# An audio-tower kernel: each pair's routing finished one step earlier, and early row tiles between the last two scatters

**Trace summary.** The page is one execution under the profiler, slowest core; times in us unless marked ns, Lnnn a source line. Parts: engine busy times, 40 slices in busy tenths (PEclk is TensorE's granted clock), DMA queues, the critical chain, the costliest instruction groups (busy, mean ns, idle before and its releaser), DMA issues.

```text
span 193.1 us, 5509 instructions
## 1 busy us (share of the span) xinstructions
PE 170.6 (88%) x1942; PEld 143.5 (74%) x1943; DVE 128.6 (67%) x464; ACT 86.8 (45%) x181; POOL 90.0 (47%) x132
## 2 busy tenths in 40 slices
PE   7899988999999999999999998999996889898200
PEld 3459766997997997997996997986755689788200
DVE  0175289569879748739829938768999979786200
ACT  3063474761822822722732731721535488794000
POOL 8234293013147146137128128132168677777780
PEclk9999999999999999999999999999999999999955
DMA  5999999901802911811002002001633677672210
GB/s 154 318 384 381 427 386 285 305 27 25 304 23 75 313 38 55 298 60 55 0 0 82 0 0 82 3 27 58 179 125 98 181 243 216 205 213 89 83 49 0
DMA packets 22555, 28.24 MB, mean 146 GB/s; under 512 B 2239, under 2 KB 20487, under 8 KB 22280
## 3 DMA queue, kind: packets, MB, share of 16 engines
q1 hardware_dynamic: 19896, 21.65, 35.8%
q0 software_dynamic: 2640, 6.34, 8.8%
HBM read 20.59 MB, written 8.31 MB: 150 GB/s over the span
## 4 chain that ended last, share of the span: by engine, by line
PE 61%; DVE 16%; DMA 9%; issue 4%; POOL 3%; SPq 2%; ACT 1%; POOLq 1%; DVEq 0%; ACTq 0%
PE ps L934 37%; PE ps L891 9%; DMA xb<-in_x_dram 3%; PE ps L1116 3%; DMA xb<-sorted_rows 3%; PE ps L972 3%; POOL out_dram L404 3%; DMA out_dram<-xb,token 3%; PE ps L1086 2%; PE ps L990 2%; DVE xb L857 2%; PE ps L868 2%; DVE wproj_lo L818 1%; DVE xT_lo L849 1%; DVE att L596 1%
## 5 line engine op out<-in xcount | busy, mean ns | idle before, releaser
L374 POOL DMA_INDIRECT sorted_rows<-row,pos x24 | 24.8, 1035 | 40.9 <-DVE pos L651 25.3
L404 POOL DMA_INDIRECT out_dram<-xb,token x31 | 30.2, 974 | 9.7 <-issue 6.4
L934 PE MATMUL ps<-wqkg_hi,xT_hi 128*128 128x264 f32 (+1 forms) x96 | 28.6, 298 | 0.4 <-DVE xT_lo L815 0.4
L934 PE MATMUL ps<-wqkg_lo,xT_hi 128*128 128x264 f32 (+1 forms) x96 | 27.1, 282 | 0.0
L934 PE MATMUL ps<-wqkg_hi,xT_lo 128*128 128x264 f32 (+1 forms) x96 | 27.1, 282 | 0.0
L388 POOL TENSOR_TENSOR hb<-h,bias_bc 128x256 f32<-128x256 f32 x24 | 16.9, 740 | 19.7 <-DVE row L616 12.2
L934 PE MATMUL ps<-wexp_hi,xT_hi 128*128 x62 | 20.1, 324 | 2.6 <-DVE xb L857 2.2
L934 PEld LDWEIGHTS ps<-wqkg_hi,xT_hi 128*128 128x128 f32 x96 | 18.1, 188 | 3.0 <-issue 3.0
L545 ACT ACTIVATE sxn<-xb 128x256 f32<-128x256 f32 x31 | 18.4, 595 | 4.0 <-DMA xb<-sorted_rows 3.9
L891 PE MATMUL ps<-xb,filt 128*32 128x256 f32 x320 | 19.5, 382 | 0.6 <-DMA xb<-in_x_dram 0.6
L934 PEld LDWEIGHTS ps<-wqkg_lo,xT_hi 128*128 128x128 f32 x96 | 18.1, 189 | 0.0
(11 more groups left out here) (160 smaller groups left out, 425.0 us busy)
## 6 DMA issues: line engine op xcount, KB each, us to landing
xb<-in_x_dram SPq DMA_DIRECT2D x16, 640.0 KB, 7.0
xb<-sorted_rows SPq DMA_DIRECT2D x31, 129.5 KB, 2.8
xb<-in_x_dram SPq DMA_DIRECT2D x8, 256.0 KB, 4.6
wexp<-in_wexpT_dram SPq DMA_DIRECT2D x2, 1024.0 KB, 10.3
sorted_rows<-zero_row SPq DMA_DIRECT2D x1, 1036.0 KB, 13.2
wqkg<-in_wqkgT_dram SPq DMA_DIRECT2D x2, 388.0 KB, 3.4
out_dram<-xb,token POOLq DMA_INDIRECT x31, 2.9
sorted_rows<-row,pos POOLq DMA_INDIRECT x24
```

The lines of the kernel that those rows point to most:

```text
L374: pool.indirect_dma_start(sorted_rows, bass.IndirectOffsetOnAxis(ap=pos[a][:, t:t + 1], axis=0), row[a][:, t, :], None, bounds_check=E * R ...
L404: pool.indirect_dma_start(out_rows, bass.IndirectOffsetOnAxis(ap=token[u][:, 0:1], axis=0), y[u], None, bounds_check=NTOK - 1, oob_is_err= ...
L934: ins = nc.tensor.matmul(o, lhsT[l](k), rhs[r](k), start=i == 0, stop=i == len(terms) - 1)
```

**Starting point.**

| | before |
|---|---|
| time, median of 3 runs | 195.74 us (195.35 to 196.02) |
| profiled execution, its own time | 195.36 us |
| profiled execution, span of the core | 193.1 us, granted TensorE clock 0.975 |
| busy share: TensorE, VectorE, ScalarE, GpSimd | 88%, 67%, 45%, 47% |
| chain of waits that ended last: TensorE, VectorE, DMA | 61%, 16%, 9% |
| output issues (line 404), 31 of them | 30.2 us busy, 974 ns each |
| scatter issues (line 374), 24 of them | 24.8 us busy, 1035 ns each |

**Computes.**

```python
h = two_levels_of_a_low_pass_wavelet(x)           # 8 taps, stride 2, twice: 16 x 192 x 256
z = layernorm(h)                                  # no scale, no shift
q, k, v = relu(z @ qkv_weight.T)                  # 32 heads of 8 channels
vk   = einsum("bnhe,bnhd->bhed", [v, 1], k)       # linear attention, over the 192 tokens of a sequence
vk_q = einsum("bhed,bnhd->bnhe", vk, q)
h = h + (vk_q[..., :8] / (vk_q[..., 8:] + 1e-15)) @ proj_weight.T + proj_bias
z = layernorm(h)
chosen = argmax(z @ gate_w.T)                     # one of 8 experts for each token
out = h + z + z @ expert_w[chosen].T              # in the reference's own order: h + (z + expert(z))
```

**Patch.**

- The places of a pair, the running expert counts, the shift of its second normalization and its scatter move from two steps behind into the step directly behind; the ninth drain step is gone.
- Within a step, TensorE now does keys and values, the projection, then the products of keys and values, then the queries; PSUM banks are exchanged to fit. VectorE does the residual and the choice of expert before the next pair's low part and the division, and the second statistics, places and shift also before them.
- In the last step row tiles 0 to 3 are sent out on GpSimd ahead of the last pair's scatter and tiles 4 and 5 behind it; ScalarE, VectorE and TensorE interleave these tiles with the last pair's projection. Filler products (`warm_up`) are placed anew.
- The plan counts in rows instead of tiles, and works on the first and last rows' jumps in one instruction; it takes fewer instructions.

The core of the diff (`...` marks what is left out; `flipped`, `normal`, `turned_hi`, `turned_lo` and `out_rows_of` are the parts of the old `tile` as functions):

```diff
--- before.py
+++ after.py
...
+AHEAD = 6
+FLOWN = 4
 GATE = 2 * C
@@ -49,7 +51,7 @@
 CONSTS = {}
 _at = 0
 for _name, _width in (("ident", P), ("mask", HALVES + HALVES // HD), ("tie", 3 * E), ("ids", 2 * 3), ("start", E), ("before", P),
...
         proj_ps, flip_ps, mean_ps = ps[:, 0:3, :], ps[:, 3:5, 0:TT * P], ps[:, 5:7, :].rearrange("p a b -> p (a b)")
         attended = ps[:, 5:7, 0:TT * KC * NUM].rearrange("p r (i e) -> p r i e", e=NUM)
-        kv_banks = ((b3, b4), (b5, b2), (b6, b7))
-        first_conv, first_flips = (b0, b1, b2), (b5, b6, b7)
-        turned, product = (b3, b4), (b5[:, 0:C], b6[:, 0:C])
-        rank_early, rank_late = b1[:, RANK:RANK + TT * E], b7[:, 0:TT * E]
...
-                if old and prev:
-
-                    pool.wait_ge(S["onehot_ready"], s - 1)
-                    if not (isinstance(s, int) and s < 3):
-                        pool.wait_ge(S["rank_done"], s - 2)
-                    nc.gpsimd.tensor_tensor(seen_part[0][:, :], seen[a][:, :], onehot[a][:, 0:E], ALU.add).then_inc(S["seen_parts"], 1)
-                    nc.gpsimd.tensor_tensor(seen_part[1][:, :], onehot[a][:, E:2 * E], onehot[a][:, 2 * E:], ALU.add).then_inc(S["seen_parts"], 1)
-                    pool.wait_ge(S["seen_parts"], 2 * (s - 1))
-                    nc.gpsimd.tensor_tensor(seen[n][:, :], seen_part[0][:, :], seen_part[1][:, :], ALU.add).then_inc(S["seen_ready"], 1)
-                    pool.wait_ge(S["seen_ready"], s - 1)
...
-                if old:
-
-                    pool.wait_ge(S["pos_ready"], s - 1)
-                    pool.wait_ge(S["shift2_ready"], s - 1)
-                    pool.wait_ge(S["id_ready"], s - 1)
-                    pool.nop(nofuse=True)
-                    for t in range(TT):
-                        pool.indirect_dma_start(sorted_rows, bass.IndirectOffsetOnAxis(ap=pos[a][:, t:t + 1], axis=0),
-                                                row[a][:, t, :], None, bounds_check=E * REGION - 1, oob_is_err=False
-                                                ).then_inc(scattered[a], 16)
...
                     pool.wait_ge(S["bias_loaded"], 16)
-                if not prev and old:
-                    tile(0, 0, 0)
-                    tile(1, 1, 0)
...
+                if prev and now:
+
+                    pool.wait_ge(S["onehot_ready"], s)
+                    if old:
+                        pool.wait_ge(S["rank_done"], s - 1)
+                    nc.gpsimd.tensor_tensor(seen_part[0][:, :], seen[n][:, :], onehot[n][:, 0:E], ALU.add).then_inc(S["seen_parts"], 1)
+                    nc.gpsimd.tensor_tensor(seen_part[1][:, :], onehot[n][:, E:2 * E], onehot[n][:, 2 * E:], ALU.add).then_inc(S["seen_parts"], 1)
+                    pool.wait_ge(S["seen_parts"], 2 * s)
+                    nc.gpsimd.tensor_tensor(seen[a][:, :], seen_part[0][:, :], seen_part[1][:, :], ALU.add).then_inc(S["seen_ready"], 1)
+                    pool.wait_ge(S["seen_ready"], s)
+                if prev:
+
+                    if not (isinstance(s, int) and s < 3):
+                        pool.wait_ge(scattered[n], 16 * TT * (turn - 2))
+                    pool.nop(nofuse=True)
+                    nc.gpsimd.tensor_scalar_add(row[n][:, :, TOKEN], row[n][:, :, TOKEN], float(2 * TT * P)).then_inc(S["id_ready"], 1)
+                    if not now:
+                        for j in range(FLOWN):
+                            tile(j, j, 0)
+                    pool.wait_ge(S["pos_ready"], s)
+                    pool.wait_ge(S["shift2_ready"], s)
+                    pool.wait_ge(S["id_ready"], s)
+                    pool.nop(nofuse=True)
+                    for t in range(TT):
+                        pool.indirect_dma_start(sorted_rows, bass.IndirectOffsetOnAxis(ap=pos[n][:, t:t + 1], axis=0),
+                                                row[n][:, t, :], None, bounds_check=E * REGION - 1, oob_is_err=False
+                                                ).then_inc(scattered[n], 16)
+                    if not now:
+                        for j in range(FLOWN, AHEAD):
+                            tile(j, j, 0)
...
@@ -495,13 +497,6 @@
                     nc.scalar.activation(h[n][:, :], conv_flat[:, 0:TT * C], ACT.Copy).then_inc(S["h_ready"], 1)
                 if prev:
                     attention_hi(s - 1, n)
-                if old and prev and not now:
-
-                    tile(-4, 4, -1)
-                if old:
-                    second_std(s - 2, a)
-                if old and prev and not now:
-                    tile(-3, 5, -1)
                 if now:
                     if not (isinstance(s, int) and s == 0):
...
+                if prev and nxt:
+                    second_std(s - 1, n)
...
+                if prev and nxt is False and now:
+                    normal(0, 0)
+                    second_std(s - 1, n)
+                    normal(1, 0)
+                    turned_hi(0)
+                    normal(2, 0)
+                    turned_hi(1)
+                    normal(3, 0)
                 if prev and not now:
-                    tile(-2, 6, -1)
-                if prev and not now:
-                    tile(-1, 7, -1)
-                if not prev and old:
-                    tile(0, 0, 0)
-                    tile(1, 1, 0)
+                    turned_hi(2)
+                    normal(4, 0)
+                    turned_hi(3)
+                    normal(5, 0)
+                    turned_hi(4)
+                    normal(6, 0)
+                    second_std(s - 1, n)
+                    turned_hi(5)
+                    normal(7, 0)
+                    turned_hi(6)
+                    normal(8, 1)
+                    turned_hi(7)
+                    normal(9, 1)
...
-            def plan_ends(n, begins, half, total, turn):
-
+            def plan_ends(n, shift, from_round, turn):
                 dve.wait_ge(S["total_done"], turn)
-                link(nc.vector.tensor_scalar_add(last_row[:, :], total, -float(P)))
-                link(nc.vector.tensor_tensor(count[:, :], total, begins, ALU.subtract))
-                link(nc.vector.tensor_scalar(part[:, :], count[:, :], 1.0 / P, half, ALU.mult, ALU.add))
-                link(nc.vector.tensor_scalar(tiles[:, :], part[:, :], ROUND, ROUND, ALU.add, ALU.subtract))
-                link(nc.vector.tensor_tensor(upto[:, :, :], over(tiles[:, :], E, E), const("upto").rearrange("p (e f) -> p e f", f=E), ALU.mult))
-                link(nc.vector.tensor_reduce(ends[:, :], upto[:, :, :], AX_X, ALU.add))
-                nc.vector.tensor_tensor(past[:, 0:n, :], over(ends[:, :], n, E), each(const("tile")[:, 0:n], n, E), ALU.is_le)
-                link(nc.vector.tensor_tensor(starts[:, :], ends[:, :], tiles[:, :], ALU.subtract))
+                link(nc.vector.scalar_tensor_tensor(rounded[:, :], total, shift, from_round, ALU.add, ALU.add))
+                nc.vector.tensor_scalar_add(edge_row[:, 1, :], total, -float(P))
+                link(nc.vector.scalar_tensor_tensor(upto[:, :, :], over(rounded[:, :], E, E), -ROUND_ROWS,
+                                                    const("upto").rearrange("p (e f) -> p e f", f=E), ALU.add, ALU.mult))
+                link(nc.vector.tensor_reduce(bounds[:, 1:], upto[:, :, :], AX_X, ALU.add))
+                nc.vector.tensor_tensor(past[:, 0:n, :], over(bounds[:, 1:], n, E), each(const("rows")[:, 0:n], n, E), ALU.is_le)
...
             def plan_late_offsets():
-                link(nc.vector.scalar_tensor_tensor(row_from[:, :], row_end[:, :], last_row[:, 0:1], row_at[:, :], ALU.add, ALU.min))
-                nc.vector.tensor_copy(r_off[:, EARLY:TILES], row_from[:, :]).then_inc(S["rows_planned"], 1)
+                link(nc.vector.scalar_tensor_tensor(row_at[:, :], jumps_to[:, 0, :], edge_row[:, 0, 0:1], const("rows")[:, 0:TILES - EARLY], ALU.add, ALU.add))
+                nc.vector.scalar_tensor_tensor(r_off[:, EARLY:TILES], jumps_to[:, 1, :], edge_row[:, 1, 0:1], row_at[:, :],
+                                               ALU.add, ALU.min).then_inc(S["rows_planned"], 1)
...
-                if prev:
+                if now and not nxt:
+                    plan_ends(EARLY, -HALF_ROWS, const("round"), 1)
+                if prev and now:
                     attention_lo(s - 1, n)
-                if prev and not now:
-                    places(s, a, rank_late)
-                    second_stats(s - 2, a)
-                    plan_early_weights()
-                if old and prev:
-                    second_rstd_shift(s - 2, a)
-                if now and not (isinstance(s, int) and s == 0):
+                if now and not nxt:
+                    token_scores(s, a, (0,))
+                    plan_jumps(const("base"))
+                    plan_rows(EARLY, 1)
+                    plan_early_offsets()
+                    token_scores(s, a, (1,))
+                    plan_weights(EARLY, 0, 1)
+                    token_scores(s, a, (2,))
```

(214 more changed lines are left out.)

184 lines of the change are left out of this document (86 added, 98 removed).

**Estimate beforehand.** The kernel was taken as bound by TensorE until about 118.5 us and by GpSimd's indirect DMA issues at the end. Terms of -5.1 + 2.5 + 0.8 + 0.3 = -1.5 us gave 194.2 us, range 192.3 to 196.4 us.

**After the run.** New time over old: 1.0296, so slower.

The changed kernel is slower: 201.25 us, median of 4 runs (200.77 to 202.76), against 195.84 us (195.35 to 196.02, 4 runs), a ratio of 1.0296 with a 95% interval of 1.0270 to 1.0322. The profiled execution took 201.59 us, with a span of 199.6 us and a mean granted TensorE clock of 0.953 (before 0.975).

What follows compares the result with a forecast made beforehand.

Steps and rivals of the forecast that it cites:

- the series at the end: From 144.88 to 187.35 us: 34 unbroken GpSimd issues, one about every 1.28 us; their start sets the kernel's end.
- the steady steps: Attention steps bound by TensorE, busy 14.91 of 14.93 us, were to keep their TensorE work.
- The sharp fit of the division to the attention flip: In steady steps the division moves from 2.3 to about 3.9 us into the step, just when the flip wants it.
- I allow 0.3 us over all steps: Loss of 0.3 us allowed over all steps for the later division on VectorE.
- the wait in the last attention step: No convolution covers VectorE's later token conversion; keys and values start about 1.4 us later than the earlier 0.37 us wait.
- the start of the last scatter: Residual at 141.2 instead of 139.31 us, last scatter at 147.4 instead of 144.88 us: a loss of 2.5 us.
- may let GpSimd idle for about 0.8 us: Loading of late rows waits for the last scatter to land, idling GpSimd: a loss of 0.8 us.
- the 5.1 us booked as a gain: Four output issues ahead of the last scatter take 4 x 1.28 = 5.1 us off GpSimd's final series.
- The way to the other side: VectorE misses the flip by 0.4 us in six steps, last scatter slips 2 us more: about 197.4 us; slower, chance 0.19.

Runs made afterwards that it cites:

- the last run: Changed kernel with weights' low parts and bias additions moved and fillers in three TensorE waits, timed against the kernel before: 198.30 us, ratio 1.0152.

**Why the prediction was wrong.**

Forecast were 194.2 us, 1.5 us faster; it took 201.25 us, 5.4 us slower.

**The main cause.** Finishing a pair's routing in the step directly behind puts it in front of the next division on VectorE, and the attention steps that have no slack for it grow. From the end of the first attention to that of the eighth the kernel before took 101.26 us and the kernel after 105.87: 4.6 of the 6.4 us by which the last output issue is late. Of these, 3.3 us arose in the three early steps, where VectorE became the limit. The other 1.3 us arose in the last attention step: there the move lengthened a wait of TensorE, and behind it the granted clock stood at 0.50. At the full clock that step took 12.98 us, less than the 13.21 before.

With the weights' low parts moved to an idle stretch, the bias additions moved behind the scatter and fillers in three waits, the whole stretch fell to 102.62 us and the kernel took 198.3 us. That is the most that was taken back. In that one profiled execution the 1.4 us left stand in the step from the first attention to the second, where ScalarE's high parts of the weights are in the chain of waits; moving them was not tried. It isn't shown what the rest of the loss (1.5%) consists of in the other executions.

**Right: the series at the end, and where it is counted from.** The end was said to be set by GpSimd's issues, one every 1.28 us, and by when the last scatter starts. The last issue came at 193.76 us, and the account 7.65 - 5.1 + 3.9 = 6.4 us closes.

**Right: the steady steps.** 14.9 us each, before and after. The sharp fit of the division to the attention flip there cost nothing.

**Failed: "I allow 0.3 us over all steps".** This was worked out from one steady step and carried to all. The first to fourth attention lost 3.3 us. These steps also make the low and high parts of the expert weights, 1.2 us an operation on VectorE. Moving one of two such VectorE operations out of the chain in each of two steps gave 1.4 us back in the trace; the order in the diff had shown where they stood. Moving GpSimd's bias additions gave 2.1 us back in the same steps, and both together, with the fillers, 2.2: either move alone leaves ScalarE as the limit of the first of these steps.

**Failed: the durations within VectorE's chain were taken as fixed.** Beside GpSimd's bias additions the three two-input operations of the choice took 0.30, 0.66 and 0.44 us instead of 0.18 each. With the additions moved behind the scatter they took 0.18 us again, and the early steps were 2.1 us shorter. The last attention step was 1.1 us shorter as well (13.39 against 14.49), but there it was the clock that stayed up: at the full clock and with the additions unmoved it took 12.98 us. The change had brought the two side by side; neither was slower by itself.

**Half right: the wait in the last attention step.** Keys and values were said to start 1.4 us later; the wait grew by 0.8 us (0.37 to 1.19). Unforeseen was what stood behind it: a granted clock of 0.50 from about 122.8 to 126.2 us, and 24 products in 4.67 us instead of about 2.9. With fillers in the wait the clock stayed at 1.00 and the step took 12.98 us instead of 14.49. But another execution with the same wait and no fillers also kept 1.00 and took 12.98 us, so the 1.5 us are the clock's and not shown to be the fillers'.

**Mis-sized: the start of the last scatter.** 2.5 us later was forecast, plus 0.3 for the steps, and 7.65 us was measured. Of it 5.2 us had built up by the end of the eighth attention. From there to the scatter it took 2.5 us longer than before (13.37 against 10.89). That this equals the forecast is chance, since the forecast counted the last attention step in. From the end of the seventh attention to the scatter the kernel before took 24.10 us, the kernel after 27.86, and the changed kernel with six filler products added in TensorE's wait of the last attention step, whose clock stayed up, 26.35. That is 2.25 us more than before, so at the full clock the 2.5 us would have been about right in sum. Within it the parts differ: 1.05 us more up to the residual, where 1.9 was forecast, and 1.2 us more from there to the scatter, where 0.6 was.

In that stretch TensorE does nothing for 1.15 us behind the attention flip. By the order in the code it loads eight weight offsets into registers there, before the first row tile and so before the projection. That the loads are what takes the time was not tested. The chain of waits of the kernel after counts it as issue:

```profile
140.16 1.15 issue
```

**Failed: "may let GpSimd idle for about 0.8 us".** It idled 3.9 us. The forecast named no tile that would wait. The first whose rows are loaded only when the last scatter has landed is tile 11. But the order on ScalarE and VectorE holds tile 8 behind that load, three tiles sooner (2.5 us), and TensorE came back from 3.8 us without work at half its clock (the other 1.4 us, of which 1.2 vanished where fillers stood in that gap and the clock stayed up). With all outputs behind the scatter the gaps vanished and the span from the eighth attention to the last issue was only 0.6 us longer (55.23 against 54.60 us). So the 5.1 us booked as a gain were worth 0.6 in these traces.

**The way to the other side** was named as the flip missed in steady steps by 0.4 us each. Steady steps missed nothing. The loss came from the steps that differ from them, and even the 197.4 us given for that way fell short of 201.25. Its own terms don't give 197.4 either: 6 x 0.4 us in place of the 0.3 allowed, and 2 us for the scatter, make 198.3.

**What to carry to other kernels.**

Before moving work into a fuller stretch of a step, cost the first and last steps by themselves: a steady step's slack says nothing of a step that also prepares weights, or has no convolution to cover a wait. Issues made ahead of a bottleneck's series gain only up to the next point where the series must wait for data; find the first item held by that data through the order of the engines, which may be several items ahead of the one that needs it. And look at what runs on GpSimd beside the moved VectorE operations, and again beside whatever GpSimd's work is moved to. A lengthened wait of TensorE can cost more than its own length, when the granted clock falls behind it.

**What the runs showed of the hardware.**

- VectorE operations of 128 x 24 elements with two SBUF tensors took 0.23 to 0.67 us beside GpSimd's additions of 128 x 256 and 0.18 us without; reductions kept their time. In return GpSimd's addition of 128 x 8 took 1.25 us beside a two-input VectorE operation of 128 x 1024, and 0.20 us alone.
- A wait of 1.19 us of TensorE, with products on both sides of it, was followed by the half clock in two executions and by the full clock in a third of the same order of work. The kernel after had longer such waits than the kernel before (1.19 against 0.37 us in the last attention step, 1.71 against 0.80 before the first attention flip, there without a fall of the clock), a lower mean clock in its four executions (0.953 to 0.968 against 0.964 to 0.978 in the eleven of the kernel before beside the last run), and a wider spread of its times.
- Where GpSimd had been waiting, an indirect DMA began some 0.8 us after the end of the VectorE operation that released it: tile 2 was ready at 148.30 us, and its issue began at 149.13.
